# A graph layer tower with a mixture-of-experts tail: first gated products placed ahead of the last vertex weighing, places of the last chain moved, third accumulator bank taken sooner, last chunk summed as a tree

## Chip, cores and metric

One core of one Trainium2 chip. The metric is the device time of one execution in microseconds; the median of three runs stands for a kernel. Engines as the profile names them: PE is TensorE (PEld its weight loads), DVE is VectorE, ACT is ScalarE, POOL is GpSimd, SP is SyncE with its DMA queue.

## The reference, cut to what matters

```python
h = tok(x)                        # (32,64,75,3) -> three graph layers -> mean over 75 vertices: 2048 tokens x 64
h = h + attn(layernorm(h))        # conv, silu, cumsum mixer; then an MLP 64 -> 256 -> 64 with exact gelu
h = h + ffn(layernorm(h))
# ffn: attention (4 heads of 16, sequences of 64 tokens), then
probs = softmax(flat @ router_w.T); tp, ti = top_k(probs, 2); tp = tp / (sum(tp) + 1e-9)
for e in range(8):                # HID = 170, all experts for all tokens
    hh = silu(flat @ w1[e].T) * (flat @ w3[e].T)
    out = out + weights[:, e:e+1] * (hh @ w2[e].T)
return x + out
```

## The kernel before, in words

Everything stays on chip; five engine programs are written out by hand and meet in semaphores. The first two graph layers run in 171 steps of 12 frames (40 in a hardware loop, 131 unrolled): layer0 (line 472), mix (486), layer1 (495 to 497) on PE, copies and relus on ACT and DVE, the weighing by the vertex mean on POOL (1097) and the sum over vertices on DVE (1323). The weighing of the last step is DVE's own (`weigh_last`, 1317), as POOL is given other work.

The 2048 tokens are 16 tiles of 128, in four groups of four tiles. Each group goes through a chain of some 60 small pieces (last layer, two norms, mixer, MLP, attention, router). A piece has a place, a step number at which each engine issues its part; `WHEN` holds one table for each group. Groups 0 and 1 lie beside the 171 steps. Group 2's last pieces (`THIRD_TAIL`) and all of group 3's (`LAST`) lie beside the blocks of the expert part; there a place counts blocks.

The expert part has 8 chunks of 2 tiles, 11 blocks of hidden rows each (8 x 170 rows in blocks of 128, the last 80): 88 blocks. For block k, PE's `up(k)` (829, 830: four matmuls into bank k%4) gives the two halves; ACT's `silu(k)` (1073) takes the first, DVE's `hidden(k)` (1617) multiplies by the second; `down(k)` (846: four matmuls, one or two experts for two tiles) adds into the two tiles' accumulator banks. `up(k)` waits for `hidden(k-4)`. `down(k)` comes four ups later, or five where it is the first of a chunk (`down_lag`). `tile_bank` gives a tile's bank: tiles 0 to 5 alternate between 4 and 5, from tile 6 on they go round 6, 4, 5. Bank 6 belongs to group 2's chain until its router logits are read. When a chunk is complete, DVE's `weigh` (1627) multiplies each tile's bank by the gates; the first `down` of the tile that has the bank next waits for that. POOL's `expert_sum` (1207, 1209) then adds the eight experts in a tree over both tiles and adds the residual; SP stores. The last chunk is summed on DVE by one reduce (1645) and an add (1647).

On every engine the order is the program's. PE at step j issues `up(j)`, then the due downs, each followed by the pieces with its number as place; ACT and DVE issue `silu(j)` or `hidden(j)`, DVE then a weighing that is due, then the pieces of place j-4. POOL takes its pieces and the sums by block number. So a piece that waits holds back the silus or products behind it. Before block 0, PE issues `up(0)` and `up(1)` inside the last step, ahead of the last layer1; their silus and products are issued behind everything of the steps:

```python
dve:  if s + 1 == steps: weigh_last(at + s, s % 2)
      vertex_sum(at + s, s % 2, col)
...
      for j in range(MOE_BLOCKS + LAG):
          if j < MOE_BLOCKS: hidden(j)
```

`up(66)` is the first that reads group 3's tokens and waits for its `tokens_low` (1479). ACT needs a table load where the function changes between silu, gelu and exp: at `gelu_a`, `gelu_b`, `exp_0` with `exp_1` and group 2's `router_exp`, and group 3's `router_exp` (1005).

Of the kernel before, what the change touches and what calls it, by code (L numbers as in the profile page):

```python
# [38 lines left out]
ALU = mybir.AluOpType  # L39
ACT = mybir.ActivationFunctionType  # L40
AX = mybir.AxisListType

P = 128
# [28 lines left out]
CHUNK = 2  # L72
# [25 lines left out]
def steps_for(g):  # L98
# [15 lines left out]

THIRD_TAIL = dict(
    copy_p1=0, values=1, divide=1, turn_y=4, copy_y=4, project=6, add_attention=8, rsqrt_3=8, residual=9, scale_twice=15,
    turn_tokens=17, tokens_high=17, tokens_low=18, router=20, logits=20, first=24, second=27, router_exp=42, gates=44)


LAST = dict(  # L120
    last_layer=2, h_tokens=2, rsqrt_0=2, h_residual=3, x_rsqrt_0=3, normalise_0=5, x_norm_0=5, turn_0=6, scale_0=6,
    mixer_in=7, copy_xc=7, convolve=7, silu_z=8, silu_xc=9, skip=9, turn_xc=10, copy_tok=10, running_sums=11, gate_y=11,
    mixer_out=13, add_mixer=13, square_1=13, rsqrt_1=13, add_x=14, normalise_1=17, turn_1=18, scale_1=18, fc1_a=19,
    gelu_a=19, fc1_b=22, gelu_b=22, fc2=25, add_mlp=25, square_2=25, rsqrt_2=25, x_rsqrt_2=26, normalise_2=29,
    x_norm_2=29, turn_2=30, scale_2=30, qk_0=31, rotate_0=31, qk_1=33, rotate_1=33, fold=35, keys_a=35, keys_b=35,
    make_values=37, copy_values=37, scores_0=38, mask_0=38, shift_0=39, scores_1=40, mask_1=40, shift_1=41, exp_0=42,
    exp_1=42, copy_p0=43, probs_0=44, probs_1=47, copy_p1=47, values=48, divide=48, turn_y=50, copy_y=50, project=51,
    add_attention=51, rsqrt_3=51, residual=52, scale_twice=54, turn_tokens=56, tokens_high=56, tokens_low=57,
    router=59, logits=59, router_exp=61, first=61, second=63, gates=65)
WRITES_BANK = ("last_layer", "turn_0", "mixer_in", "turn_xc", "running_sums", "mixer_out", "turn_1", "fc1_a", "fc1_b",  # L130
               "fc2", "turn_2", "qk_0", "qk_1", "fold", "make_values", "scores_0", "scores_1", "probs_0", "probs_1",
               "values", "turn_y", "project", "turn_tokens", "router")
# [40 lines left out]

def down_lag(k):

    return LAG + 1 if k % NHB == 0 else LAG


# [2 lines left out]

def tile_bank(n):

    return 4 + n % 2 if n < 6 else RING[(n - 6) % 3]


def tile_in_bank(n):
# [36 lines left out]
def program(nc, x, gcn, tail, moe, out):  # L224
    ctx = ExitStack()
    with ctx:
# [3 lines left out]
        def sem(name):  # L230
            return ctx.enter_context(nc.semaphore(name))
# [131 lines left out]
        def lanes(name):  # L363
# [25 lines left out]
        e_summed, silu_ready, hh_ready, eo_summed, eo_gated, out_ready, stored = (  # L389
            sem("e_summed"), sem("silu_ready"), sem("hh_ready"),  # L390
            sem("eo_summed"), sem("eo_gated"), sem("out_ready"), sem("stored"))
        pool_chain = sem("pool_chain")
        dve_chain = sem("dve_chain")

# [13 lines left out]
        @block.sync  # L408
        def _(sp):
            first = GCN_AT[FIRST][0]  # L410
            sp.dma_start(gcn_sb[:, 0:first], gcn[:, 0:first]).then_inc(gcn_loaded, 16)
            sp.dma_start(x_tile[:], x[0:V, :]).then_inc(x_loaded, 16)
            sp.dma_start(gcn_sb[:, first:], gcn[:, first:]).then_inc(gcn_rest_loaded, 16)
            for j in range(GTILES):

                sp.wait_ge(gx_part2, j + 1)
                if j:
                    for half in range(2):
                        sp.wait_ge(rows_loaded[half], LOADS * j)
                sp.dma_start(gx_rows.rearrange("p c f v -> f (p c) v"),  # L420
                             gx_parts[:].rearrange("f p c v -> f (p c) v")).then_inc(rows_stored, 16)
                if j == 0:
                    sp.wait_ge(ones_ready, 1)
                if j + 1 < GTILES:
                    sp.wait_ge(gx_summed, j + 1)
                    sp.dma_start(x_tile[:], x[(j + 1) * V:(j + 2) * V, :]).then_inc(x_loaded, 16)
                sp.wait_ge(rows_stored, 16 * (j + 1))

                for half in range(2):
                    if (2 * j + half) * STEPS // 2 >= NSTEP:  # L430
                        continue
                    if j:

                        sp.wait_ge(h1_summed, 2 * (STEPS * (j - 1) + STEPS // 2 * (half + 1)))
                    row = 0
                    for part in range(3):
                        n = 3 - part
                        sp.dma_start(gxr[row:row + n * CIN, half, :],
                                     gx_rows[part:part + 1, :, half * GF // 2:(half + 1) * GF // 2, :]
                                     .rearrange("p c f v -> p c (f v)").to_broadcast([n, CIN, GF // 2 * V])  # L440
                                     ).then_inc(rows_loaded[half], 16)
                        row += n * CIN
                if j == 0:
                    sp.dma_start(tail_sb[:], tail).then_inc(tail_loaded, 16)
                    sp.dma_start(moe_sb[:], moe).then_inc(moe_loaded, 16)
            for c in range(CHUNKS):
                tiles = slice(CHUNK * c, CHUNK * (c + 1))
                sp.wait_ge(out_ready, c + 1)
                sp.dma_start(out.rearrange("(j p) c -> p j c", p=P)[:, tiles, :],
                             y_tok[:, tiles, :]).then_inc(stored, 16)  # L450
            sp.wait_ge(stored, 16 * CHUNKS)

        @block.tensor
        def _(pe):
# [413 lines left out]
        def _(act):  # L868
# [41 lines left out]
            def tile(i, steps):  # L910
                at = i * STEPS
                for s in range(steps or STEPS):
                    if not steps or s + 2 < steps:
                        h1_relu(at + s + 2, s % 2)
                    if not steps or s + 1 < steps:
                        g_copy(at + s + 1, (s + 1) % 2)
                    if steps:
                        beside(s)
                    h2_relu(at + s, s % 2)
                    if s % STEPS == 0 and not (steps and s + STEPS > steps):  # L920
                        act.wait_ge(rows_stored, 16 * (i + s // STEPS + 1))
                        gx_copy(i + s // STEPS + 1)

            def norm_scale(n, g, scale, bias=None):

# [141 lines left out]
                tile(i, 0)  # L1067
            tile(LOOP, REST)

            def silu(k):  # L1070
                rows = block_of_hidden(k % NHB)[0]
                act.wait_ge(e_summed, k + 1)
                act.activation(act_h[0:rows, k % UPS, :], ps[0:rows, k % UPS, 0:CT], ACT.Silu).then_inc(silu_ready, 1)  # L1073

            for j in range(MOE_BLOCKS):
                silu(j)
                for grp in range(NG if j >= LAG else 0):
                    pieces(grp, REST + j - LAG)

        @block.gpsimd  # L1080
        def _(pool):
# [130 lines left out]
            for k in range(MOE_BLOCKS + 1):  # L1212
                for grp in range(NG):
                    pieces(grp, REST + k)
                if k and k % NHB == 0 and k < MOE_BLOCKS:
                    expert_sum(k // NHB - 1)

        @block.vector
        def _(dve):
# [93 lines left out]
            def weigh_last(k, par):  # L1313
# [4 lines left out]
                                  mean_a[:].rearrange("p (a v) -> p a v", a=1).to_broadcast([P, SF, V]),  # L1318
                                  ALU.mult).then_inc(h2_free, 1)

            def vertex_sum(k, par, col):
                dve.wait_ge(h2_free, k + 3)
                dve.tensor_reduce(sums[:, col], split(h2w[:, par, :], SF), AX.X, ALU.add).then_inc(h2w_free, 1)  # L1323
# [6 lines left out]
            def tile(i, steps):  # L1330
                at = i * STEPS
                for s in range(steps or STEPS):
                    if not steps or s + 4 < steps:
                        h1_relu(at + s + 4, s % 2)
                    col = bass.ds(i * GF + s * SF, SF) if not steps else slice(i * GF + s * SF, i * GF + (s + 1) * SF)
                    if s + 1 == steps:
                        weigh_last(at + s, s % 2)
                    vertex_sum(at + s, s % 2, col)
                    if not steps or s + 3 < steps:
# [270 lines left out]
                tile(i, 0)  # L1610
            tile(LOOP, REST)

            def hidden(k):
                b = k % NHB
                rows = block_of_hidden(b)[0]
                dve.wait_ge(silu_ready, k + 1)
                dve.tensor_tensor(hh[0:rows, b, :], act_h[0:rows, k % UPS, :], ps[0:rows, k % UPS, CT:2 * CT],  # L1617
                                  ALU.mult).then_inc(hh_ready, 1)

            def weigh(c, t):  # L1620

                j = c * CHUNK + t
# [7 lines left out]
                                  ALU.mult).then_inc(eo_gated, 1)  # L1630

            for j in range(MOE_BLOCKS + LAG):
                if j < MOE_BLOCKS:
                    hidden(j)
                c, left = divmod(j - LAG, NHB)
                if left == NHB - 1 and c >= 0:
                    weigh(c, 0)
                if left == 0 and 0 < c:
                    weigh(c - 1, 1)
                for k in range(NG if j >= LAG else 0):  # L1640
                    pieces(k, REST + j - LAG)
            weigh(CHUNKS - 1, 1)
            two = slice(TILES - CHUNK, TILES)
            dve.wait_ge(eo_gated, TILES)
            link(dve.tensor_reduce(x_tok[:, two, :], eo.rearrange("p t (e c) -> p t c e", e=NE), AX.X, ALU.add))
            dve.wait_ge(resid_ready, NG)
            dve.tensor_tensor(y_tok[:, two, :], x_tok[:, two, :], h_tok[:, two, :], ALU.add).then_inc(out_ready, 1)

# [108 lines left out]
```

## Time and profile before

| | us |
|---|---|
| median of three runs (lowest, highest) | 888.55 (885.72, 889.95) |
| the profiled execution | 881.91 |
| its span | 879.8 |
| busy in the span: PE, PEld | 833.2, 782.8 |
| busy: DVE, ACT, POOL | 661.1, 572.8, 477.4 |
| mean granted TensorE clock | 0.987 of full |

A view by stretches gives for each stretch its length, then the busy time and the number of instructions of PE, PEld, DVE, ACT and POOL, then the granted clock of TensorE as a share of full speed, the DMA share and GB/s. A timeline row gives start, duration, engine, line, operation, what it writes and reads, and the shape; in brackets the idle time of the engine before it and what ended it. Matmuls are pipelined, so their durations overlap, and the distance between starts is what they cost.

### The profile page before, as it was taken

How to read it: one execution, taken by the hardware profiler on the slowest of the kernel's cores; microseconds unless marked ns; L12 is line 12 of the kernel's file. 1: busy time of each engine (PE TensorE's matmuls, PEld its weight loads, DVE VectorE, ACT ScalarE, POOL GpSimd, SP SyncE). 2: the span in 40 equal slices, each digit the busy share in tenths (PEclk: the TensorE clock that was granted, in tenths of full speed). 3: DMA queues.
4: the chain of work that ended last, by engine and by line, in shares of the span. 5: the costliest groups of instructions: out<-in, count | busy, mean ns of one | idle time of the engine just before them, and what ended most of it. 6: DMA issues, size and time to landing. Idle time of an engine off the chain costs nothing.

```text
span 879.8 us, 17239 instructions
## 1 busy us (share of the span) xinstructions
PE 833.2 (95%) x6592; PEld 782.8 (89%) x6592; DVE 661.1 (75%) x1123; ACT 572.8 (65%) x944; POOL 477.4 (54%) x717
## 2 busy tenths in 40 slices
PE   4999999999999999999999999999999999888887
PEld 2999999999899998999989998999989988878787
DVE  5578778778887776868897776887878778565574
ACT  2567766786767667776767667767676677454442
POOL 3365556557856575557565665565745745344122
PEclk8899999999999999999999999999999999999998
DMA  3300001000101001001000010010010100000000
GB/s 109 129 13 22 16 6 22 22 11 13 23 2 22 21 3 24 16 8 23 10 13 21 3 23 18 7 23 11 14 22 2 22 14 1 1 4 7 5 4 10
DMA packets 25278, 16.21 MB, mean 18 GB/s; under 512 B 22274, under 2 KB 23924, under 8 KB 24954
## 3 DMA queue, kind: packets, MB, share of 16 engines
q1 hardware_dynamic: 25210, 15.29, 7.1%
q8 instruction: 44, 0.72, 0.3%
q14 instruction: 24, 0.20, 0.1%
HBM read 11.91 MB, written 3.38 MB: 17 GB/s over the span
## 4 chain that ended last, share of the span: by engine, by line
PE 79%; DVE 10%; ACT 4%; POOL 2%; issue 2%; DMA 1%; SPq 0%; POOLq 0%; DVEq 0%
PE ps L486 38%; PE ps L472 8%; PE ps L495 7%; PE ps L497 7%; PE ps L496 6%; PE ps L846 3%; PE ps L829 1%; DVE buf_r L1305 1%; DVE buf L1323 1%; PE ps L830 1%; PE ps L461 1%; POOL buf L1097 1%; PE ps L630 1%; PE ps L661 1%; DVE buf L1310 1%
## 5 line engine op out<-in xcount | busy, mean ns | idle before, releaser
L1097 POOL TENSOR_TENSOR buf<-buf,mean_a 128x300 f32<-128x300 f32 x510 | 382.0, 777 | 302.0 <-ACT buf L891 296.7
L486 PE MATMUL ps<-gcn_sb,buf 113*128 113x150 f32 x2736 | 391.1, 295 | 5.6 <-DVE buf_r L1305 4.7
L486 PEld LDWEIGHTS ps<-gcn_sb,buf 113*128 113x128 f32 x2736 | 361.0, 190 | 7.2 <-DVE buf_r L1305 6.0
L881 ACT ACTIVATE buf_r<-ps 128x450 fp32r<-128x450 f32 x342 | 185.8, 547 | 119.5 <-PE ps L486 119.3
L1305 DVE TENSOR_TENSOR buf_r<-ps,buf_r 128x450 fp32r<-128x450 f32 x342 | 210.1, 624 | 52.0 <-ACT buf_r L881 50.6
L891 ACT ACTIVATE buf<-ps,c,bn_t 128x900 f32<-128x900 f32 x171 | 188.2, 1100 | 86.8 <-PE ps L497 86.5
L1310 DVE TENSOR_SCALAR buf<-ps 113x512 f32<-113x512 f32 x171 | 117.8, 689 | 97.9 <-PE ps L472 96.6
L1323 DVE TENSOR_REDUCE buf<-buf 128x12 f32<-128x900 f32 (+1 forms) x171 | 184.7, 1080 | 7.5 <-POOL buf L1097 7.3
L495 PE MATMUL ps<-buf_r,w1g_h 128*128 128x450 f32 x342 | 142.8, 418 | 0.7 <-ACT buf L891 0.7
L497 PE MATMUL ps<-buf_r,w1g_l 128*128 128x450 f32 x342 | 125.4, 367 | 0.0
L496 PE MATMUL ps<-buf_r,w1g_h 128*128 128x450 f32 x342 | 125.1, 366 | 0.0
L472 PEld LDWEIGHTS ps<-w_b,buf_g 128*113 128x113 bf16 x1368 | 99.7, 132 | 23.4 <-issue 12.3
L472 PE MATMUL ps<-w_b,buf_g 128*113 128x128 bf16 x1368 | 106.7, 221 | 8.4 <-DMA buf_g<-gx_rows 7.2
L885 ACT ACTIVATE buf<-ps 113x512 f32<-113x512 f32 x171 | 100.7, 589 | 20.3 <-PE ps L472 19.5
L497 PEld LDWEIGHTS ps<-buf_r,w1g_l 128*128 128x128 f32 x342 | 64.4, 188 | 5.5
L495 PEld LDWEIGHTS ps<-buf_r,w1g_h 128*128 128x128 f32 x342 | 64.2, 188 | 4.6 <-ACT buf L891 1.0
L496 PEld LDWEIGHTS ps<-buf_r,w1g_h 128*128 128x128 f32 x342 | 65.0, 190 | 2.9
L1073 ACT ACTIVATE buf<-ps 128x256 f32<-128x256 f32 (+1 forms) x88 | 32.5, 384 | 49.7 <-PE ps L830 48.8
L1617 DVE TENSOR_TENSOR buf_g<-buf,ps 128x256 f32<-128x256 f32 (+1 forms) x88 | 35.2, 416 | 37.1 <-ACT buf L1073 36.7
L846 PE MATMUL ps<-moe_sb,buf_g 128*128 128x128 f32 (+2 forms) x352 | 54.9, 281 | 8.1 <-DVE buf L1627 8.1
L846 PEld LDWEIGHTS ps<-moe_sb,buf_g 128*128 128x128 f32 (+1 forms) x352 | 49.1, 200 | 9.7 <-DVE buf L1627 6.5
L829 PE MATMUL ps<-f_r,w_h 128*128 128x256 f32 (+1 forms) x176 | 53.3, 327 | 3.1 <-DVE buf_g L1617 3.1
(176 smaller groups left out, 647.2 us busy)
## 6 DMA issues: line engine op xcount, KB each, us to landing
gx_rows<-gx_parts SPq DMA_DIRECT2D x22, 126.6 KB, 3.8
buf_g<-gx_rows SPq DMA_DIRECT2D x43, 63.3 KB
moe_sb<-moe SPq DMA_DIRECT2D x1, 2064.0 KB, 12.4
x_tile<-x SPq DMA_DIRECT2D x22, 84.4 KB, 3.6
buf_g<-gx_rows SPq DMA_DIRECT2D x43, 42.2 KB
tail_sb<-tail SPq DMA_DIRECT2D x1, 1269.5 KB, 7.7
buf_g<-gx_rows SPq DMA_DIRECT2D x43, 21.1 KB
gcn_sb<-gcn SPq DMA_DIRECT2D x1, 586.0 KB, 3.8
```

The costliest lines, as they stand in the source:

```text
L472: mm = pe.matmul(ps[0:BR, 2 * b // BLOCKS, b % (BLOCKS // 2) * C1:(b % (BLOCKS // 2) + 1) * C1], gxr[:, half, at:at + BR], w0_b[:], start= ...
L486: mm = pe.matmul(g_ps[:, v, at:at + 2 * V], h1[:, par, b, :], g("mix", BR)[:, b % 2 * 2 * V:(b % 2 + 1) * 2 * V], start=(k == 0), stop=(k ...
L495: pe.matmul(h2_ps[:, v, :], w1g_h[:], gh[:, par, cols], start=True, stop=False)
L496: pe.matmul(h2_ps[:, v, :], w1g_h[:], gl[:, par, cols], start=False, stop=False)
L497: mm = pe.matmul(h2_ps[:, v, :], w1g_l[:], gh[:, par, cols], start=False, stop=True)
L846: mm = pe.matmul(ps[:, tile_bank(n), e * C:(e + ne) * C], hh[0:rows, b, t * P:(t + 1) * P], m("w2", rows)[:, b * 2 * C:(b * 2 + ne) * C], ...
L881: act.activation(gh[:, par, v * HALF:(v + 1) * HALF], g_ps[:, v, :], ACT.Copy).then_inc(g_high, 1)
L891: act.activation(split(h2[:, par, :], 2), h2_ps, ACT.Relu, bias=c1[:, 0:1], scale=bn_t[:, 1, C1:C1 + 1]).then_inc(h2_ready, 1)
L1097: a = pool.tensor_tensor(split(h2w[:, par, :], SF)[:, cols, :], split(h2[:, par, :], SF)[:, cols, :], mean_a[:].rearrange("p (a v) -> p a ...
L1305: dve.tensor_tensor(gl[:, par, cols], g_ps[:, v, :], gh[:, par, cols].bitcast(F32), ALU.subtract).then_inc(g_ready, 1)
L1310: dve.tensor_scalar(h1[:, par, BLOCKS // 2:, :].rearrange("v k c -> v (k c)"), h1_ps[:, 1, :], 0.0, None, ALU.max).then_inc(h1_ready[1], 1)
L1323: dve.tensor_reduce(sums[:, col], split(h2w[:, par, :], SF), AX.X, ALU.add).then_inc(h2w_free, 1)
```

## The change

- `THIRD_TAIL`: `router_exp` from place 42 to 46 and `gates` from 44 to 50.
- `LAST`: the pieces up to `gate_y` one place earlier; from `turn_1` on one to four places later, with wider spacing ahead of `turn_2`, `make_values` and the exps; the router's four last pieces at 67 to 71.
- `silu(0)`, `silu(1)` ahead of the last `h2_relu` on ACT; `hidden(0)`, `hidden(1)` ahead of `weigh_last` on DVE.
- `down(11)` one more up later; `weigh(0, 1)` directly behind `weigh(0, 0)`.
- Bank 6 joins the accumulators from tile 4 on.
- In the last chunk POOL sums tile 14 and DVE tile 15, each in a tree of adds; each has a store of its own.

```diff
 THIRD_TAIL = dict(
...
-    turn_tokens=17, tokens_high=17, tokens_low=18, router=20, logits=20, first=24, second=27, router_exp=42, gates=44)
+    turn_tokens=17, tokens_high=17, tokens_low=18, router=20, logits=20, first=24, second=27, router_exp=46, gates=50)
 LAST = dict(
-    last_layer=2, h_tokens=2, rsqrt_0=2, h_residual=3, x_rsqrt_0=3, normalise_0=5, x_norm_0=5, turn_0=6, scale_0=6,
-    mixer_in=7, copy_xc=7, convolve=7, silu_z=8, silu_xc=9, skip=9, turn_xc=10, copy_tok=10, running_sums=11, gate_y=11,
-    mixer_out=13, add_mixer=13, square_1=13, rsqrt_1=13, add_x=14, normalise_1=17, turn_1=18, scale_1=18, fc1_a=19,
-    gelu_a=19, fc1_b=22, gelu_b=22, fc2=25, add_mlp=25, square_2=25, rsqrt_2=25, x_rsqrt_2=26, normalise_2=29,
-    x_norm_2=29, turn_2=30, scale_2=30, qk_0=31, rotate_0=31, qk_1=33, rotate_1=33, fold=35, keys_a=35, keys_b=35,
-    make_values=37, copy_values=37, scores_0=38, mask_0=38, shift_0=39, scores_1=40, mask_1=40, shift_1=41, exp_0=42,
-    exp_1=42, copy_p0=43, probs_0=44, probs_1=47, copy_p1=47, values=48, divide=48, turn_y=50, copy_y=50, project=51,
-    add_attention=51, rsqrt_3=51, residual=52, scale_twice=54, turn_tokens=56, tokens_high=56, tokens_low=57,
-    router=59, logits=59, router_exp=61, first=61, second=63, gates=65)
+    last_layer=1, h_tokens=1, rsqrt_0=1, h_residual=2, x_rsqrt_0=2, normalise_0=4, x_norm_0=4, turn_0=5, scale_0=5,
+    mixer_in=6, copy_xc=6, convolve=6, silu_z=7, silu_xc=8, skip=8, turn_xc=9, copy_tok=9, running_sums=10, gate_y=10,
+    mixer_out=13, add_mixer=13, square_1=13, rsqrt_1=13, add_x=14, normalise_1=17, turn_1=19, scale_1=19, fc1_a=20,
+    gelu_a=20, fc1_b=23, gelu_b=23, fc2=26, add_mlp=26, square_2=26, rsqrt_2=26, x_rsqrt_2=27, normalise_2=30,
+    x_norm_2=30, turn_2=32, scale_2=32, qk_0=33, rotate_0=33, qk_1=35, rotate_1=35, fold=37, keys_a=37, keys_b=37,
+    make_values=40, copy_values=40, scores_0=41, mask_0=41, shift_0=42, scores_1=43, mask_1=43, shift_1=44, exp_0=46,
+    exp_1=46, copy_p0=47, probs_0=48, probs_1=51, copy_p1=51, values=52, divide=52, turn_y=54, copy_y=54, project=55,
+    add_attention=55, rsqrt_3=55, residual=56, scale_twice=58, turn_tokens=60, tokens_high=60, tokens_low=61,
+    router=63, logits=63, first=67, router_exp=68, second=69, gates=71)
 def down_lag(k):
+    if k == NHB:
+        return LAG + 2
     return LAG + 1 if k % NHB == 0 else LAG
 def tile_bank(n):
-    return 4 + n % 2 if n < 6 else RING[(n - 6) % 3]
+    return 4 + n % 2 if n < 4 else RING[(n - 4) % 3]
 # SP
-            for c in range(CHUNKS):
+            for c in range(CHUNKS - 1):
...
+            for tile, ready, n in ((TILES - 1, last_ready, 1), (TILES - 2, out_ready, CHUNKS)):
+                sp.wait_ge(ready, n)
+                sp.dma_start(out.rearrange("(j p) c -> p j c", p=P)[:, tile, :], y_tok[:, tile, :]).then_inc(stored, 16)
 # ACT, last step
+                    if s + 1 == steps:
+                        for k in range(UPS // 2):
+                            silu(k)
                     h2_relu(at + s, s % 2)
 # POOL, behind the blocks
+            pool.wait_ge(eo_gated, TILES - 1)
+            half = NE * C // 2
+            while half >= C:
+                link(pool.tensor_tensor(eo[:, 0, 0:half], eo[:, 0, 0:half], eo[:, 0, half:2 * half], ALU.add))
+                half //= 2
+            pool.tensor_tensor(y_tok[:, TILES - 2, :], eo[:, 0, 0:C], h_tok[:, TILES - 2, :], ALU.add).then_inc(out_ready, 1)
 # DVE, last step
                     if s + 1 == steps:
+                        for k in range(UPS // 2):
+                            hidden(k)
                         weigh_last(at + s, s % 2)
 # DVE, blocks
                 if left == NHB - 1 and c >= 0:
                     weigh(c, 0)
-                if left == 0 and 0 < c:
+                    if c == 0:
+                        weigh(c, 1)
+                if left == 0 and 1 < c:
                     weigh(c - 1, 1)
...
             weigh(CHUNKS - 1, 1)
-            two = slice(TILES - CHUNK, TILES)
-            dve.wait_ge(eo_gated, TILES)
-            link(dve.tensor_reduce(x_tok[:, two, :], eo.rearrange("p t (e c) -> p t c e", e=NE), AX.X, ALU.add))
+            half = NE * C // 2
+            while half >= C:
+                dve.wait_ge(eo_gated, TILES)
+                link(dve.tensor_tensor(eo[:, 1, 0:half], eo[:, 1, 0:half], eo[:, 1, half:2 * half], ALU.add))
+                half //= 2
             dve.wait_ge(resid_ready, NG)
-            dve.tensor_tensor(y_tok[:, two, :], x_tok[:, two, :], h_tok[:, two, :], ALU.add).then_inc(out_ready, 1)
+            dve.tensor_tensor(y_tok[:, TILES - 1, :], eo[:, 1, 0:C], h_tok[:, TILES - 1, :], ALU.add).then_inc(last_ready, 1)
```

## Rows read from the trace of the kernel before

**Rows 1.** Busy times of the last long stage; columns in the table above.
```profile
744.00:874.00 130.00, 114.04 (x933) 107.82 (x932) 77.98 (x191) 61.03 (x132) 42.77 (x81) 0.96 0.02 5
```

**Rows 2.** Who waited for whom, TensorE, 753 to 874 us: total, times, longest.
```profile
PE ps L846 <- DVE buf L1627: 8.1, 6, 3.3
...
PE ps L551 <- DVE n_tok L1361: 2.4, 3, 1.5
PE ps L648 <- ACT buf_ch L970: 0.8, 1, 0.8
```

**Rows 3.** Timeline of TensorE: start, duration, [idle before <- releaser].
```profile
753.67 0.39 PE L829 MATMUL ps<-f_r,w_h 128*128 128x256 f32 x1 [2.94 <-DVE buf_g L1617]
...
760.15 0.36 PE L829 MATMUL ps<-f_r,w_h 128*128 128x256 f32 x1
...
772.02 0.41 PE L846 MATMUL ps<-moe_sb,buf_g 128*128 128x64 f32 x2 [1.02 <-DVE buf L1627]
...
789.29 0.41 PE L846 MATMUL ps<-moe_sb,buf_g 128*128 128x64 f32 x2 [1.07 <-DVE buf L1627]
...
825.89 0.69 PE L846 MATMUL ps<-moe_sb,buf_g 128*128 128x64 f32 x2 [3.32 <-DVE buf L1627]
...
836.01 0.61 PE L699 MATMUL ps<-tail_sb,n_ch 128*128 128x128 f32 x4
...
841.94 0.63 PE L706 MATMUL ps<-gcn_sb,n_twice 128*128 128x128 f32 x4 [0.54 <-DVE n_twice L1470]
...
855.00 0.94 PE L846 MATMUL ps<-moe_sb,buf_g 128*128 128x64 f32 x6 [1.79 <-DVE buf L1627]
```

**Rows 4.** Busy times in three stretches; the 0.50 and 0.51 are the granted clock.
```profile
754.30:756.90 2.60, 2.60 (x13) 2.42 (x12) 1.15 (x3) 1.24 (x3) 0.00 (x0) 0.50 0.00 0
826.00:829.40 3.40, 3.40 (x17) 3.40 (x18) 1.03 (x3) 1.37 (x4) 0.00 (x0) 0.51 0.01 2
856.60:859.90 3.30, 3.30 (x19) 3.30 (x17) 1.53 (x4) 0.96 (x3) 2.54 (x4) 0.50 0.00 0
```

**Rows 5.** Timeline of TensorE, two blocks next to each other.
```profile
868.45 0.36 PE L829 MATMUL ps<-f_r,w_h 128*128 128x256 f32 x1
...
869.37 0.36 PE L829 MATMUL ps<-f_r,w_h 128*128 128x256 f32 x1
```

**Rows 6.** Timeline of ScalarE at the entry and at the exp switch.
```profile
749.38 1.10 ACT L891 ACTIVATE buf<-ps,c,bn_t 128x900 f32<-128x900 f32 x1 [1.66 <-PE ps L497]
750.50 1.28 ACT L1073 ACT_TABLE_LOAD   x1
751.80 1.21 ACT L1073 ACTIVATE buf<-ps 128x256 f32<-128x256 f32 x4
...
820.52 1.28 ACT L1005 ACT_TABLE_LOAD   x1
...
824.39 0.38 ACT L1073 ACTIVATE buf<-ps 128x256 f32<-128x256 f32 x1
```

**Rows 7.** Timeline of VectorE.
```profile
750.07 1.09 DVE L1323 TENSOR_REDUCE buf<-buf 128x12 f32<-128x900 f32 x1 [2.68 <-POOL buf L1097]
751.08 1.09 DVE L1317 TENSOR_TENSOR buf<-buf,mean_a 128x900 f32<-128x900 f32 x1
...
764.29 0.42 DVE L1361 TENSOR_TENSOR n_tok<-d_tok,row_t 128x256 f32<-128x256 f32 x1 [0.55 <-POOL row_t L1135]
...
781.21 0.92 DVE L1361 TENSOR_TENSOR n_tok<-d_tok,row_t 128x256 f32<-128x256 f32 x1 [0.62 <-POOL row_t L1135]
...
844.05 0.76 DVE L1479 SCALAR_TENSOR_TENSOR f_r<-ps,tail_sb,f_r 64x512 fp32r<-64x512 f32 x1
```

**Rows 8.** Timeline of all engines, the tail.
```profile
875.45 1.91 DVE L1645 TENSOR_REDUCE x_tok<-buf 128x128 f32<-128x1024 f32 x1
877.39 0.29 DVE L1647 TENSOR_TENSOR y_tok<-x_tok,h_tok 128x128 f32<-128x128 f32 x1
877.71 0.37 SPq L449 DMA_DIRECT2D out<-y_tok  x1
```

More of the change, by code:

```diff
@@ L391, in program @@
             sem("eo_summed"), sem("eo_gated"), sem("out_ready"), sem("stored"))
+        last_ready = sem("last_ready")
         pool_chain = sem("pool_chain")
@@ L450, in _ @@
                              y_tok[:, tiles, :]).then_inc(stored, 16)
-            sp.wait_ge(stored, 16 * CHUNKS)
+            for tile, ready, n in ((TILES - 1, last_ready, 1), (TILES - 2, out_ready, CHUNKS)):
+                sp.wait_ge(ready, n)
+                sp.dma_start(out.rearrange("(j p) c -> p j c", p=P)[:, tile, :], y_tok[:, tile, :]).then_inc(stored, 16)
+            sp.wait_ge(stored, 16 * (CHUNKS + 1))
         @block.tensor
@@ L922, in tile, with silu @@
                         gx_copy(i + s // STEPS + 1)
+            def silu(k):
+                rows = block_of_hidden(k % NHB)[0]
+                act.wait_ge(e_summed, k + 1)
+                act.activation(act_h[0:rows, k % UPS, :], ps[0:rows, k % UPS, 0:CT], ACT.Silu).then_inc(silu_ready, 1)
             def norm_scale(n, g, scale, bias=None):
@@ L1068, in _ @@
             tile(LOOP, REST)
[L1070 to L1073, printed above, removed]
             for j in range(MOE_BLOCKS):
-                silu(j)
+                if j >= UPS // 2:
+                    silu(j)
                 for grp in range(NG if j >= LAG else 0):
@@ L1319, in weigh_last, with hidden @@
                                   ALU.mult).then_inc(h2_free, 1)
+            def hidden(k):
+                b = k % NHB
+                rows = block_of_hidden(b)[0]
+                dve.wait_ge(silu_ready, k + 1)
+                dve.tensor_tensor(hh[0:rows, b, :], act_h[0:rows, k % UPS, :], ps[0:rows, k % UPS, CT:2 * CT],
+                                  ALU.mult).then_inc(hh_ready, 1)
             def vertex_sum(k, par, col):
@@ L1611, in _ @@
             tile(LOOP, REST)
[L1613 to L1618, printed above, removed]
             def weigh(c, t):
@@ L1632, in _ @@
             for j in range(MOE_BLOCKS + LAG):
-                if j < MOE_BLOCKS:
+                if UPS // 2 <= j < MOE_BLOCKS:
                     hidden(j)
```

## The prediction

> **What bounds the kernel now.** I read the busy times of the last stage first, then who waited for whom on TensorE, then its instructions in order of time, then the same on ScalarE and VectorE where a wait ended. The change edits nothing that runs before 744 us. From 744 to 874 us, where the gated products run, TensorE is busy 114.04 of 130 us [rows 1]. It waits there mainly for VectorE's weighing of a bank (8.1 us in six waits) and for n_tok (2.4 us in three, the longest 1.5) [rows 2]. The six are 1.02, 0.43, 1.07, 0.43, 3.32 and 1.79 us; four stand at the head of a stall in [rows 3], the two of 0.43 us follow at once on the second tile. Before them is 2.94 us for the first product of VectorE. After three of these (2.94, 3.32 and 1.79 us) the granted clock was 0.50, 0.51 and 0.50 for some 3 us, so the lower of the two levels, 1.2 GHz [rows 4]; after the shorter ones it stayed full. So the bound is TensorE, and what can be taken away is its waits and the slow stretches behind them. After it comes a tail of some 6 us with VectorE and one store.
>
> **Yardsticks.** A block (up of one block, down of an earlier one) is 0.92 us of TensorE at the full clock: two neighbours start at 868.45 and 869.37 [rows 5]; up 0.48, down 0.44. A slow stretch of 3.4 us does half of its work and costs 1.6 us.
>
> **Entry.** Before, ScalarE runs the last h2_relu (749.38 to 750.48), loads the silu table (1.28 us) and only then feeds VectorE, which puts the last weighing (751.08) and another vertex sum, 1.1 us each, ahead of hidden(0) [rows 6, 7]. After, the load can start when the h2_relu before ends (1.66 us ahead of the last one, 747.7), beside TensorE's up(1) and layer1; two silus of about 0.4 us end at 749.8, and the last h2_relu is delayed by 0.4 us, hidden by VectorE's vertex sum of 750.07. hidden(0) follows that sum at 751.1 to 751.5, so up(4) starts near 751.6 instead of 753.67: 2.1 us. The idle time falls to 0.9 us, below those after which the clock stayed full, so the stretch from 753.67 to 760.15 [rows 3] should run at full clock: its three ups, three downs, values and last_layer are 4.7 us of work and took 6.5, so 1.8 us. Against that VectorE now comes 0.8 us later to the last chain's h_tokens (the displaced weighing, vertex sum and hidden(2) to (5) are queued in front), and TensorE waits so much longer at turn_0. Net 3.1 us; bounds 1.3 (the clock drops all the same) and 3.9.
> The rows show the table load from 750.50 to 751.78 and the first silu at 751.80, 0.02 us behind it [rows 6]. The Trainium skill, ScalarE: Activation LUTs, What ACT_TABLE_LOAD costs, puts every switch at 2.66 us, 1.38 of it a drain. By that rule the last h2_relu, its vertex sum and last_layer would come later and the gain would be an estimated 0.5 us smaller; the trace disagrees with it here.
>
> **Chunk boundary at block 11.** One more up ahead of down(11), and weigh(0,1) directly behind weigh(0,0) instead of behind another hidden. The mixer pieces also sit one place earlier, so VectorE's backlog is 0.9 us shorter when block 10 ends. Both waits (1.02 and 0.43) go; what is late next is gate_y, now behind two weighings, for which mixer_out keeps a small wait. Gain 1.5; bounds 0.5 and 1.8.
>
> **Block 22.** Tile 4 takes bank 6, which group 2's router logits have left by place 20, so its down starts without waiting; tile 5 goes to bank 4 and waits for tile 2's weighing as before. But gelu_a moves from place 19 to 20, nearer to that weighing, and its two table loads then delay exactly silu(25) and hidden(25), behind which the weighing is queued. I make that one wait of 1.9 us in place of 1.07 and 0.43 [rows 3] and the gaps beside them: gain 0.2. Bounds: minus 1.6 (its length is that of the 1.79 us wait behind which the clock fell) and plus 1.5.
>
> **Spacing in the last chain.** turn_1 gets six blocks behind mixer_out instead of five: its wait, 0.7 us of the 2.4 for n_tok, goes. turn_2 gets six behind fc2: 0.9 of 1.5 us goes. make_values gets three blocks behind fold: the 0.8 us for ScalarE's key copies goes [rows 2, 3]. Gain 2.4; bounds 1.0 and 2.8.
>
> **The exp switch at block 44.** Before, ScalarE loads exp behind silu(46), does three exps and loads silu again, 3.87 us in all (820.52 to silu(47) at 824.39) [rows 6]; weigh(3,0) is queued behind the hidden(47) thus delayed, and TensorE stands 3.32 us in the middle of down(44), then 3.4 us slow. After (place 46, behind silu(50)) the weighing is past. TensorE has ups 51 to 54 in hand: from silu(50)'s end, hidden(51) is ready at 4.7 us, and TensorE reaches up(55) at about 4.4, having waited 0.5 us for the first exp at probs_0. New waits 0.8 us. Gain 3.3+1.6-0.8 = 4.1; bounds 0 (the same wait at up(55)) and 4.9. The third group's gates move with its exp and still lie four blocks ahead of weigh(4,0).
>
> **The place where the change costs.** project moves to place 55, behind a boundary, where down(56) follows at once. Before, from project's start to turn_tokens' start took 5.9 us with a wait of 0.54 [rows 3]. After, TensorE has 0.4+4.1 us of work there (five downs, but four ups): wait 1.4, so 0.9 lost. Then turn_tokens is at place 60 and tokens_low at 61, and up(66) waits for tokens_low; before there were four places more. tokens_low ended 2.9 us after turn_tokens started (841.94 to 844.81) [rows 3, 7]; TensorE has 0.4+0.9 us of work: 1.6 us of new wait. The two waits make 3.0 idle in 4.3 us, so I expect the clock to fall behind them: 1.6 more. Loss 4.1; bounds 2.5 and 5.5.
>
> **Block 66 and the last router.** The stall of 1.79 us and the slow stretch of 1.6 came from router_exp's table loads and router_second ahead of weigh(5,0). After, they come behind the boundary, at places 68 and 69; the delay of hidden(73) to (76) reaches up(77), (78) and (80) as about 0.3+0.9+0.1 us. Gain 3.4-1.3 = 2.1; bounds 0.5 and 3.4.
>
> **Tail.** A reduce of 1.91 us and an add of 0.29 [rows 8] become a tree of four adds, about 0.42+0.29+0.2+0.2 = 1.1 us: 1.1 gained on VectorE, 0.4 given back to the second store's issue (0.37 us) [rows 8]. But GpSimd now adds tile 14 at the same time. The same normalising product of VectorE (two SBUF operands, 256 wide) took 0.42 us at 764.29 and 0.92 us at 781.21, where GpSimd ran an add [rows 7]; four such delays would be 2.0. So from minus 1.3 to plus 0.7; I take 0, since GpSimd's adds cover only a part of the four.
> The Trainium skill, SBUF — State Buffer, Who interferes with whom, says that a VectorE instruction with two SBUF inputs contends with a GpSimd instruction that reads SBUF, and that tensor_reduce never does; the trace agrees with the first half (0.92 against 0.42 us). By it the tail would be an estimated 0.4 us longer than before, against the 0.7 shorter without it.
>
> **Sum.** 3.1+1.5+0.2+2.4+4.1+2.1 = 13.4 gained, 4.1 lost: 9.3 us. The profiled execution took 881.91 us (its span is 879.8), so 872.6 for it; the median of the three runs is 888.55, 6.6 us above that execution, and I carry the difference over: 879.2 us. All of it is TensorE's time, since nothing behind it is shortened.
>
> **Rivals.** (A) Forecast, 0.62. (B) The stalls only move: the exp switch comes back whole at up(55) (4.1 lost) and block 22's wait lowers the clock (1.6 lost). Gain 3.6, 884.9 us. For it: ScalarE's work is unchanged, and TensorE has a lead of four ups. Against: four ups and downs hide nearly all of 4.7 us. 0.17. (C) Better than forecast: no slow stretch at up(66) (1.6) and only half of its two waits (1.5). Gain 12.4, 876.1 us, 0.16. For it: after the 1.5 us at turn_2 alone the clock stayed full. (D) Slower: the clock. The new waits from block 22 on are smaller but more frequent (1.9, 0.6, 0.5, 0.3, 1.4, 1.6, 1.3 us), and TensorE stays at the lower level between them. A microsecond there costs 0.5, so from 19 us more of it the change is a loss; 30 us cost 15: 894.2 us. Against it: each of the three slow stretches of before ended while TensorE worked on, and the stage as a whole had a clock of 0.96 [rows 1]. 0.05.
>
> **Numbers.** About 0.5%, 4.4 us, is what a measurement of this kernel can tell from no change; faster by more means below 884.1. A and C lie there; of B, whose bounds spread some 2 us around 884.9, a few hundredths fall there. The rest of B is no change. Hence faster 0.80, same 0.15, slower 0.05. Range 874.0 to 885.5: C and 2 us of its bounds at the low end, B at the high end.
>
> **What would show it.** Silu table load near 747.7 and up(4) near 751.6; no VectorE wait at down(44) and down(66), no granted clock of 0.5 around 754, 826 and 857 us of the old count; short waits at probs_0 and up(55); waits of about 1.4 us at turn_tokens and 1.6 at up(66), a slow stretch behind; a span near 870.5. Wrong if up(4) still waits for the vertex sum's successor, if up(66) waits over 3 us, or if the clock is low in more than two stretches.

## The result and the profile after

The changed kernel took 871.96 us (median of six runs, 870.16 to 873.73), the kernel before 885.43 in its six (880.26 to 889.95). The ratio is 0.9864 with an interval from 0.9833 to 0.9895: 12.0 us less, between 9.3 and 14.8. The two medians by themselves are 13.5 us apart, inside that interval. The forecast was 879.2 us in a range from 874.0 to 885.5, that is 9.3 us off 888.55. The direction was right; the time lies outside the range.

The profiled execution of the changed kernel took 872.30 us, its span is 870.2. Line numbers have moved (829 is now 835, 846 is 852, 1073 is 936, 1617 is 1341, 1627 is 1645).

TensorE's waits between the last layer1 and the last weighing, who waited for whom: total, times, longest.

```profile
PE ps L712 <- DVE n_twice L1495: 2.5, 2, 1.7
PE ps L835 <- DVE buf_g L1341: 1.9, 4, 0.8
PE ps L852 <- DVE buf L1645: 1.7, 1, 1.7
PE ps L835 <- DVE f_r L1504: 1.4, 1, 1.4
PE ps L557 <- DVE n_tok L1386: 0.6, 1, 0.6
...
PE ps L681 <- issue: 0.4, 1, 0.4
```

The 8.1 us in six waits for the weighing of a bank [rows 2] have become 1.7 in one; the wait for the first product fell from 2.94 [rows 3] to 0.80 us. New are f_r (up(66)) and the longer n_twice. The timeline of TensorE, heads of the stalls:

```profile
752.80 0.38 PE L835 MATMUL ps<-f_r,w_h 128*128 128x256 f32 x1 [0.80 <-DVE buf_g L1341]
...
785.25 1.29 PE L852 MATMUL ps<-moe_sb,buf_g 128*128 128x64 f32 x6 [1.65 <-DVE buf L1645]
...
837.12 0.63 PE L712 MATMUL ps<-gcn_sb,n_twice 128*128 128x128 f32 x4 [1.73 <-DVE n_twice L1495]
...
840.03 0.39 PE L835 MATMUL ps<-f_r,w_h 128*128 128x256 f32 x1 [1.37 <-DVE f_r L1504]
...
853.42 0.39 PE L835 MATMUL ps<-f_r,w_h 128*128 128x256 f32 x1 [0.72 <-DVE buf_g L1341]
```

Busy times by stretch (last columns: granted clock, DMA share, GB/s):

```profile
754.30:756.90 2.60, 2.60 (x46) 2.44 (x45) 2.57 (x7) 0.42 (x2) 0.00 (x0) 1.00 0.03 6
786.30:789.40 3.10, 3.10 (x15) 2.74 (x13) 0.15 (x1) 1.09 (x3) 2.81 (x4) 0.55 0.00 0
837.00:841.00 4.00, 2.51 (x21) 2.35 (x21) 1.80 (x4) 1.15 (x3) 2.16 (x4) 1.00 0.10 20
454.50:457.50 3.00, 2.78 (x11) 2.78 (x12) 2.96 (x6) 0.37 (x1) 2.83 (x5) 0.51 0.00 0
```

One low-clock stretch is left in the last stage, behind block 22's wait, in place of three [rows 4]. Behind up(66) there is none. There is one at 454 us, in a part of the program that the change does not touch; the first profile of the kernel before did not have it, and ten of the thirteen profiles of this case do. With it the changed kernel reaches its last layer1 later (749.13 against 747.87 us), so the stage is best measured from there to the last weighing: 126.3 us before (to 874.13), 115.7 after (to 864.83), 10.6 less. From the last weighing to the end of the span it is 5.4 instead of 5.7 us.

The entry on ScalarE and the tail, in order of time:

```profile
749.00 1.28 ACT L936 ACT_TABLE_LOAD   x1
750.30 0.66 ACT L936 ACTIVATE buf<-ps 128x256 f32<-128x256 f32 x2
750.84 1.11 ACT L897 ACTIVATE buf<-ps,c,bn_t 128x900 f32<-128x900 f32 x1
```

```profile
864.83 1.29 DVE L1645 TENSOR_TENSOR buf<-ps,moe_sb 128x512 f32<-128x512 f32 x2 [1.35 <-PE ps L852]
865.60 1.72 POOL L1230 TENSOR_TENSOR buf<-buf 128x256 f32<-128x256 f32 x3 [3.95 <-DVE buf L1645]
866.15 1.25 DVE L1666 TENSOR_TENSOR buf<-buf 128x256 f32<-128x256 f32 x3
867.40 0.32 POOL L1232 TENSOR_TENSOR y_tok<-buf,h_tok 128x64 f32<-128x64 f32 x1
867.43 0.37 DVE L1669 TENSOR_TENSOR y_tok<-buf,h_tok 128x64 f32<-128x64 f32 x1
867.83 0.82 SPq L456 DMA_DIRECT2D out<-y_tok  x2
```

The table load now lies ahead of the last h2_relu, again 0.02 us before its silu. In the tail, VectorE and GpSimd end together, and the two stores are issued in 0.82 us instead of 0.37 [rows 8].

### The profile page after: what moved, and what is told of

The parts are those of the page before. It is cut to its first block, busy times and chain, and to the rows that moved or that the text cites. A ratio compares the mean times of both kernels' runs of the same rounds, so it can differ in the third digit from the quotient of the medians.

```text
span 870.2 us, 17248 instructions
## 1 busy us (share of the span) xinstructions
PE 830.2 (95%) x6592; PEld 780.0 (90%) x6592; DVE 660.9 (76%) x1125; ACT 572.6 (66%) x944; POOL 481.1 (55%) x721
## 4 chain that ended last, share of the span: by engine, by line
PE 81%; DVE 10%; ACT 4%; POOL 2%; issue 2%; DMA 1%; SPq 0%; POOLq 0%; DVEq 0%
PE ps L492 38%; PE ps L478 8%; PE ps L501 7%; PE ps L503 7%; PE ps L502 7%; PE ps L852 3%; PE ps L835 2%; PE ps L836 1%; DVE buf_r L1321 1%; DVE buf L1346 1%; PE ps L467 1%; POOL buf L1107 1%; PE ps L615 1%; PE ps L636 1%; PE ps L667 1%
## 5 line engine op out<-in xcount | busy, mean ns | idle before, releaser
L852 PE MATMUL ps<-moe_sb,buf_g 128*128 128x128 f32 (+2 forms) x352 | 51.4, 273 | 1.7 <-DVE buf L1645 1.7
L852 PEld LDWEIGHTS ps<-moe_sb,buf_g 128*128 128x128 f32 (+1 forms) x352 | 46.4, 192 | 2.3 <-DVE buf L1645 1.8
```

The lines of the kernel that those rows point to most:

```text
L852: mm = pe.matmul(ps[:, tile_bank(n), e * C:(e + ne) * C], hh[0:rows, b, t * P:(t + 1) * P], m("w2", rows)[:, b * 2 * C:(b * 2 + ne) * C], ...
```

## The experiments

**The four parts alone.** Each is the kernel before with one part of the change; in the first, ScalarE also has silu(k) ahead of h2_relu, as in the change.

```diff
# e1_entry
                     if s + 1 == steps:
+                        for k in range(UPS // 2):
+                            hidden(k)
                         weigh_last(at + s, s % 2)
# e2_places: THIRD_TAIL and LAST as in the change
# e3_banks: down_lag, tile_bank and the order of weigh(0, 1) as in the change
# e4_tail: the trees on DVE and POOL, last_ready and the two stores as in the change
```

> The kernel before with the first two gated products ahead of the last weighing, and nothing else of the change. Theory 1 (the parts add, each is worth the waits it takes from TensorE): TensorE's first wait for a product falls from 2.9 to about 0.8 us, no stretch at a granted clock of 0.5 follows, the span is some 3 to 4 us shorter (ratio about 0.996). Rival (the kernel before has more low-clock time in its usual runs than in the one profiled, and what the change takes away is mainly that): the ratio is below 0.993 already here.

> The kernel before with the new places of the last two chains alone. Theory 1: no wait at down(44) and down(66), waits of about 1.4 to 1.7 us at turn_tokens and at up(66), and both waits at block 22 longer, as tiles 4 and 5 still take banks 4 and 5; 4 to 6 us shorter (ratio 0.993 to 0.995). Rival: the chain's latency ties the end down and the last chain's later places give the gain back; within 1 us of before.

> The kernel before with the bank order, the longer lag of down(11) and the earlier weighing alone. Theory 1: the pair of waits at block 11 nearly gone, the second of block 22 gone; 1.5 to 2.5 us shorter, ratio 0.997 to 0.998. Rival: TensorE waits for the same events later in the chain, no change.

> The kernel before with the last chunk summed as a tree on two engines and stored in two pieces, alone. Theory 1: from the end of the last matmul to the end of the span 0.3 us less than before (5.4 instead of 5.7), as the adds on the two engines delay one another. Rival: without that contention the tail would be 0.7 us shorter; with a full one 0.4 us longer.

Measured, as ratios to the kernel before on the same chip: entry 0.9945 (0.9925 to 0.9964), places 0.992 (0.9897 to 0.9942), banks 0.998 (0.9961 to 1.0), tail 1.001 (0.9991 to 1.0029). Their product is 0.9856, so within the noise the parts add up to the whole. The interval of the banks reaches 1.0, so alone they are not told from no change. With the entry the forecast ratio was 0.996 and the rival's below 0.993; 0.9945 lies between, and its interval holds the first. In the profiles the waits are mostly where they were expected: with the entry, 0.81 us ahead of up(4); with the places, none at down(44) and down(66), but 1.28 at block 11, 1.91 and 0.43 at block 22, 1.73 at turn_tokens and 1.37 at up(66); with the banks, 0.28 left at block 11 (and 1.08 at mixer_out, behind gate_y) and one of 0.43 at block 22. In e4_tail the tail takes 5.4 us (875.52 to 880.9). Neither rival of the tail came true; 0.3 us is below what the ratio can resolve. Entry and places came out somewhat above what was expected of their waits, and the profile of e1_entry shows why this has to be looked at closely: its span (881.7 us) is longer than that of the kernel before, though the wait is gone. Its busy times by stretch:

```profile
802.20:810.50 8.30, 8.30 (x34) 7.35 (x35) 3.59 (x7) 1.15 (x3) 2.90 (x4) 0.50 0.00 0
828.00:831.00 3.00, 3.00 (x15) 3.00 (x16) 0.74 (x2) 1.15 (x3) 0.00 (x0) 0.50 0.01 3
859.00:862.00 3.00, 3.00 (x17) 3.00 (x15) 1.16 (x4) 0.77 (x2) 2.73 (x4) 0.51 0.00 0
```

The low-clock stretch behind the entry is gone, those behind down(44) and down(66) are there, and one of 8 us follows the wait for turn_2 (1.50 us at 798.93), which was no trouble in the first profile.

**Does the clock follow the waiting?** The kernel before, with its first wait filled.

```diff
+                if j == UPS:
+                    pe.wait_ge(lg_ready[1], 1)
+                    pe.wait_ge(gx_copied, GTILES)
+                    for _ in range(12):
+                        pe.matmul(ps[:, 7, :], f_r[:, 0:P], f_r[:, 0:4 * P], start=True, stop=True)
                 if UPS // 2 <= j < MOE_BLOCKS:
                     up(j)
```

> The kernel before, with twelve 512-column products of tokens (results unused, into bank 7) ahead of up(4), where TensorE stands for 2.9 us. They are some 2.5 us of work inside the wait. Theory 1 (the slow stretch follows from the idle time): no granted clock of 0.5 around 754 us, up(4) as late as before, last_layer of the last chain some 1.5 us earlier, the span 1 to 2 us shorter. Rival (the clock falls for another reason): the slow stretch stays.

The busy times by stretch of this kernel:

```profile
754.00:758.00 4.00, 3.81 (x53) 3.32 (x52) 2.56 (x8) 1.15 (x3) 0.00 (x0) 1.00 0.00 0
773.00:776.00 3.00, 3.00 (x16) 3.00 (x16) 2.10 (x4) 0.38 (x1) 2.76 (x5) 0.50 0.00 0
803.00:811.80 8.80, 8.80 (x33) 6.95 (x33) 3.57 (x7) 1.43 (x4) 3.75 (x8) 0.54 0.00 0
831.00:834.00 3.00, 3.00 (x16) 3.00 (x17) 0.84 (x2) 1.19 (x4) 0.00 (x0) 0.50 0.01 3
```

up(4) comes as late as before (5.80 us behind the last layer1), but at full clock (first row), and last_layer starts 9.9 us behind that layer1 instead of 11.5. So idle time was the cause of this stretch, and 1.5 us its price: the rival falls. One execution would be thin evidence, but the other profiles agree: the stretch stands behind this wait of 2.9 us in all five that have it (the kernel before, e2, e3, e4, e9), and in none of the eight where the wait is filled or cut to 0.8 us. Over the whole time no gain is resolved (0.9991, 0.9962 to 1.002; a gain of 1.5 us would be 0.9983, inside the interval). This profile has stretches at 773 and at 803 us, behind waits of 1.0+0.4 and 1.5 us, which the first profile of the kernel before ran through at full clock.

**The kernel before once more.**

> The kernel before, profiled once more. Theory 1 (waits are the same in every execution, slow stretches are not): all waits of TensorE above 0.5 us within 0.03 us of the first profile; low-clock stretches at other or more places, and the time with the mean granted clock: about 882 us at 0.988, 884 at 0.983, 886 at 0.980. Rival: the waits themselves differ where the time differs.

The timeline of TensorE in it, heads of the stalls, and then its busy times by stretch:

```profile
756.20 0.39 PE L829 MATMUL ps<-f_r,w_h 128*128 128x256 f32 x1 [2.93 <-DVE buf_g L1617]
...
776.11 0.41 PE L846 MATMUL ps<-moe_sb,buf_g 128*128 128x64 f32 x2 [1.02 <-DVE buf L1627]
...
806.77 0.41 PE L551 MATMUL ps<-gcn_sb,n_tok 128*128 128x128 f32 x2 [1.50 <-DVE n_tok L1361]
...
835.62 0.63 PE L846 MATMUL ps<-moe_sb,buf_g 128*128 128x64 f32 x2 [3.32 <-DVE buf L1627]
...
864.76 0.43 PE L846 MATMUL ps<-moe_sb,buf_g 128*128 128x64 f32 x2 [1.79 <-DVE buf L1627]
```

```profile
456.50:459.50 3.00, 3.00 (x15) 3.00 (x15) 2.96 (x5) 0.55 (x1) 2.75 (x5) 0.56 0.00 0
757.00:762.50 5.50, 5.50 (x51) 5.21 (x50) 1.66 (x5) 1.38 (x4) 0.00 (x0) 0.52 0.01 3
777.90:781.00 3.10, 3.10 (x17) 3.10 (x16) 2.05 (x4) 0.39 (x1) 2.86 (x4) 0.50 0.02 5
808.70:818.50 9.80, 9.80 (x38) 8.18 (x37) 3.76 (x7) 1.39 (x4) 3.72 (x6) 0.50 0.02 5
834.90:838.40 3.50, 2.77 (x14) 2.78 (x14) 1.02 (x4) 1.15 (x3) 0.00 (x0) 0.62 0.01 2
```

The waits above 0.5 us are those of the first profile to 0.01 us [rows 3]. The time is 890.1 us instead of 881.91, and the low-clock stretches are five instead of three: at 456, 757 (longer), 778, 809 (9.8 us and more) and 835, while the one behind down(66) is missing. (Every profile has two more that are not counted here, one in the first 30 us and one behind the last matmul.) Together the five last about 27 us and the three of the first profile about 10. Half of the 17 us between them is 8.6 us, an estimate of what they cost; the execution took 8.2 us longer. From the last layer1 (750.40) to the last weighing (882.32) it is 131.9 us instead of 126.3, with the same instructions and the same waits.

The mean granted clock is on record for most executions. In 19 executions of the kernel before on one chip it is 0.984 on average, with times from 881.87 (clock 0.989) to 886.43 us (0.980), and 884.06 in the median. In others it goes to 889.64 (0.979) and 893.01 (0.974). The profiled execution of 881.91 us had 0.987. The changed kernel's six have 0.988 to 0.991.

**The two waits that the change leaves, and one that it makes longer.** All three start from the changed kernel. The eighth count of norm_ready[1] in e7 is the last group's n_twice.

```diff
# e6_gelu_later
-    mixer_out=13, add_mixer=13, square_1=13, rsqrt_1=13, add_x=14, normalise_1=17, turn_1=19, scale_1=19, fc1_a=20,
-    gelu_a=20, fc1_b=23,
+    mixer_out=13, add_mixer=13, square_1=13, rsqrt_1=13, add_x=14, normalise_1=17, turn_1=19, scale_1=19, fc1_a=21,
+    gelu_a=21, fc1_b=23,
# e7_pool_later, POOL's block loop
+                if k == 5 * NHB + 1:
+                    pool.wait_ge(norm_ready[1], 8)
                 for grp in range(NG):
                     pieces(grp, REST + k)
-                if k and k % NHB == 0 and k < MOE_BLOCKS:
+                if k and k % NHB == 0 and k < MOE_BLOCKS and k != 5 * NHB:
                     expert_sum(k // NHB - 1)
+                if k == 5 * NHB + 2:
+                    expert_sum(4)
# e10_chain_earlier: probs_1 to logits one place earlier
+    probs_1=50, copy_p1=50, values=51, divide=51, turn_y=53, copy_y=53, project=54, add_attention=54, rsqrt_3=54,
+    residual=55, scale_twice=57, turn_tokens=59, tokens_high=59, tokens_low=60, router=62, logits=62
```

> The changed kernel with fc1_a and gelu_a at place 21 instead of 20, so behind silu(25) and the weighing of tile 2. Theory 1: the wait of 1.65 us in down(22) and the slow stretch behind it go (3.1 us together in the profiled execution), nothing takes their place; ratio about 0.003 under that of the changed kernel. Rival: fc2 or fc1_b then waits for the gelus, and the time is that of the changed kernel.

> The changed kernel with GpSimd's residual of the last group and the sum of chunk 4 behind VectorE's n_twice instead of beside it. Theory 1 (two SBUF operands against GpSimd's adds): n_twice takes 0.7 us instead of 1.73, TensorE's wait at turn_tokens falls from 1.73 to about 0.7, span 1.0 us shorter. Rival: n_twice is slow by itself, no change.

> The changed kernel with the last chain one place earlier from probs_1 to logits, so that project (place 54) lies ahead of the boundary at block 55 and tokens_low (60) a block further from up(66). Theory 1: the waits at turn_tokens (1.73) and up(66) (1.37) fall to about 0.7 and 0.5, 0.3 us come up at probs_1; span 1.5 to 2 us shorter. Rival: the values or the divide wait instead and the sum of the waits stays.

e6: the wait in down(22) and the low-clock stretch are gone, 869.64 us, ratio 0.985 (0.9797 to 0.9902). Two waits of 0.44 and 0.71 us for a product come up behind it. The interval holds the changed kernel's ratio too; that the wait and its stretch go is read from the profile.

e7: 870.93 us, 0.9849 (0.9801 to 0.9898); the timeline of VectorE:

```profile
835.44 0.69 DVE L1499 TENSOR_TENSOR n_twice<-x_new,row_t 128x512 f32<-128x512 f32 x1 [1.26 <-POOL row_t L1145]
```

n_twice takes 0.69 us instead of 1.73, and TensorE's wait is 0.69 us. Beside the kernel before's residual on GpSimd it had taken 1.19. The Trainium skill, SBUF — State Buffer, Who interferes with whom, has it that a VectorE instruction with two SBUF inputs contends with a GpSimd instruction that reads SBUF; this pair of runs agrees. Here the change moved expert_sum(4) beside n_twice: place 55 is a chunk boundary on GpSimd's list too.

e10: 869.85 us, 0.9818 (0.9774 to 0.9862); waits of 1.17 and 0.46 us instead of 1.73 and 1.37 (expected were about 0.7 and 0.5), and 0.28 at probs_1. The sum of the waits falls by 1.2 us. Block 22's wait of 1.65 us is there as before, but this time with no low-clock stretch behind it.

**The tail undone in the changed kernel.**

> The changed kernel with the last chunk summed and stored as before. Theory 1: the end of the span comes 0.3 us later behind the last matmul (5.7 instead of 5.4), ratio within 0.001 of that of the changed kernel. Rival: the tree is worth the 1 us that VectorE's instructions lose.

872.1 us, 0.9874 (0.982 to 0.9928): within noise of the changed kernel. Its span is 870.4 us. So the tail is a small part of the gain seen from this side too.

**The mends together:** gelu_a and fc1_a at 21, the chain of e10, and `pool.wait_ge(norm_ready[1], 8)` at block 55.

> The changed kernel with three mends: gelu_a and fc1_a at place 21, the last chain one place earlier from probs_1 to logits, and GpSimd's residual and sum of chunk 4 behind n_twice. Theory 1 (waits add): 3 us for the first with its slow stretch, 2 for the second, 0.5 for the third; ratio to the kernel before 0.980 to 0.983. Rival: the clock's stretches fall elsewhere and the time is that of the changed kernel, 0.986.

868.91 us (867.96 to 869.13), ratio 0.9809 (0.9776 to 0.9843), mean clock 0.991 to 0.993, no low-clock stretch in the last stage. The longest wait left there is 0.81 us. The ratio is in the expected range. Against the changed kernel this is about 0.5%, measured on different chips with intervals that overlap, so the order of these two is not shown; both beat the kernel before.

## Why the prediction missed

**The step that failed is the last one of the sum:** "the median of the three runs is 888.55, 6.6 us above that execution, and I carry the difference over". The sum against the profiled execution gave 872.6 us, and the profiled execution of the changed kernel took 872.30.

The 7.2 us between the forecast and the measured time divide as follows. The kernel before has 888.55 us as the median of three runs and 885.43 of six: 3.1 us. Those 885.43 lie 3.5 us above its profiled execution, while the changed kernel's median lies 0.3 us under its own. The last 0.3 us are 872.6 against 872.30. So what was carried over was no constant of the measurement. Nor does a profiled execution differ from the others by a constant: in e1_entry it is the slowest of five, in e3_banks the fastest of ten.

In e9_before_again an execution 8.2 us longer has the same waits and more low-clock stretches. Two of the added ones follow waits that both profiles of the kernel before have, at 776 and 806 us in e9, and that the change takes away; their stretches go with them, and the changed kernel does not inherit this part. The added one at 456 us is not of that kind: the changed kernel has it too. The same error hid a part of the gain: I priced the three stretches that one profile showed, where a usual execution has more. In the 19 executions the mean clock is 0.984, in the profiled one 0.987. By these executions (881.87 us at 0.989, 886.43 at 0.980) that difference is worth about 1.5 us, an estimate; it is the size of the step, not a proof of it. The clocks of the first six executions of the kernel before are not known, so for their medians of 888.55 and 885.43 the cause is argued, not shown. In three later sets of executions its median was 884.06, 883.3 and 885.13, so 888.55 was high for a median.

**That 872.6 met 872.30 is partly luck.** From the last layer1 to the last weighing the gain was 10.6 us, and 0.3 in the tail, against 9.3 forecast; the changed kernel had lost 1.3 us before that stage, where nothing was changed. And within the stage two terms missed by 1.5 us and more in opposite directions, block 22 and the place where the change costs. Both are the clock: a stretch came where I had none, and none came where I had one.

The terms of the sum, the measured ones from the starts of the `up`s ahead of which both kernels have done the same work:
- **Entry**, forecast 3.1, measured 3.2. up(4) came 3.67 us behind the last layer1 instead of 5.80: the 2.1 us. No low clock followed (1.5 us, as in e5_fill). The later h_tokens cost 0.45 (a wait of 0.65 instead of 0.20 at turn_0), not 0.8. Alone it is worth 4.9 us by the ratio (3.2 to 6.6), which holds the 3.2; whether the rest is real is not shown.
- **Block 11**, forecast 1.5, measured 2.4: both waits are gone, also mixer_out's of 0.28. From up(16) to up(21) it took 8.3 us before (770.36 to 778.64) and 5.4 after (768.84 to 774.26), with 0.4 us of work now lying ahead. This is above my upper bound of 1.8.
- **Block 22**, forecast 0.2, measured -1.6: a wait of 1.65 us where I had 1.9, and the low clock behind it, which I had only as a bound. From up(26) to up(31) it took 9.2 us before (787.03 to 796.23) and 10.7 after (782.24 to 792.99). So the term was about 1.8 us too good. e6 shows the cause of the wait, gelu_a's loads ahead of the weighing.
- **Spacing**, forecast 2.4, measured 2.5: turn_1, turn_2 and make_values do not wait any more; but group 2's turn_tokens waits 0.76 instead of 0.21 us, a step that I had left as it was.
- **Exp switch**, forecast 4.1, measured 4.5: 0.35 at probs_0 and 0.16 at up(55) instead of 0.5 and 0.3; 3.32 us and its stretch gone. (By the starts this term and the next come to 1.9 together; they are parted by the waits.)
- **The place where the change costs**, forecast -4.1, measured -2.6: 1.73 (I had 1.4, without GpSimd's tree beside n_twice) and 1.37 (I had 1.6), but no low clock behind them, in the profile of the change or those of e6, e7, e8, e10 and e11. This is rival C's clock without its shorter waits.
- **Block 66 and the router**, forecast 2.1, measured 2.1: up(77) and up(78) come 0.3 and 1.0 us late by their starts (850.30, 851.52, 853.42 us, where neighbours are 0.92 apart), the 1.3 that I had. The profile counts 0.72 of it as idle.
- **Tail**, forecast 0, measured 0.3.

Of rival B one half came, the low clock behind block 22's wait, and the other did not: the exp switch stayed hidden. D did not come: the stretches did not multiply, they became fewer.

## What to carry to other kernels

Which of TensorE's waits of 1 to 2 us get a low-clock stretch behind them differs between executions of the same program, so price the stretches as chances over all long waits, and read the mean granted clock of several runs before taking one profiled execution as typical. A difference between a profile and a median is not to be carried over to the changed kernel unless it is known what it is made of.

When a chain is moved by a few places, look at what else is keyed to the new place on every engine: here gelu's table loads came ahead of a weighing, and GpSimd's chunk sum beside a VectorE product.

## What was unexpected of the hardware

- Over the thirteen profiles the wait of 2.9 us at the entry was followed by a low-clock stretch in five of five, and that of 3.3 us at down(44) in six of six. The shorter ones were followed by it only at times: 1.8 us at down(66) in three of six, 1.5 us at turn_2 in three of six, 1.0 and 0.4 us at block 11 in two of five, 1.65 us at block 22 in three of four (not in e10).
- After 3.0 us of waiting in two pieces within 4.6 us (1.73 and 1.37), the clock stayed at full in all four profiles that have both (the change, e2, e6 and e8).
- Low-clock stretches come in different lengths: about 3.4 us in most cases, about 7 us behind the entry in e2 and e9, and about 10 us behind the wait of 1.5 us at turn_2 (e1, e5, e9), in a part with full work. The windows shown above are shorter than the stretches.
- VectorE's 128x512 product of two SBUF operands took 0.69, 1.19 or 1.73 us: alone, beside a GpSimd add of 128x256 and beside one of 128x512.
